# An edge sort taken out of the dense stage, and nearly all edge gathers moved into the dense stages, in a graph network kernel

### Which function is being tuned?

```python
h = relu(layernorm(x))
# layer 1, twice: message = h[src] @ W[l, type], averaged over the edges of one (type, dst),
#                 h' = sum over types at dst + h @ root[l] + bias[l]; relu after the first
xW = einsum('ni,rio->rno', h, W)
seg = etype * N + dst
agg = segment_sum(xW[etype, src], seg) / max(cnt, 1)
h = agg.reshape(R, N, -1).sum(axis=0) + h @ root + bias
x = x + h
# layer 2: graph attention over the same edges, softmax over the edges of a source, 4 heads
h = relu(layernorm(x))
alpha = leaky_relu(e_src[row] + e_dst[col]); alpha = softmax of alpha over equal row
out = x + segment_sum(alpha * (h @ w_gat)[col], row) + bias
```

### Which lines change?

The destination sort becomes a stage of its own inside the setup block, ahead of the first dense stage. In it VectorE keeps the comparisons and moves, ScalarE takes the copy of the values that a stage keeps and the copy back of turned values, and TensorE turns keys and values separately. In both layers the first 97 groups are gathered in the dense stage (30 and 38 kept on chip, the rest spooled) and only the last 3 in the edge stage, all ahead of its scatters. SyncE's queue stores the spool instead of GpSimd's. The remaining list work follows in dense blocks 3 to 11, the products of an edge group are split over two steps of the pipeline, and VectorE copies all results of the first dense stage. Buffers for the source list are allocated later, and the constant work on the attention weights moves into the list work.

```diff
 RB = 8
 NB = 98
 BLK = P * RB
-LATE = [[b for b in range(GA) if b % 5 in (1, 3)], [b for b in range(GA) if b % RING == RING - 1]]
+LATE = [list(range(GA - 3, GA))] * 2
 EARLY = [[b for b in range(GA) if b not in late] for late in LATE]
-KEPT = (20, 36)
+KEPT = (30, 38)
 SPOOL = [len(EARLY[l]) - KEPT[l] for l in range(2)]
-SORT_PIECES = 15
+PUT_AWAY = (KEPT[0] + 5, KEPT[1])
+LIST_ASKS, FIRST_ASK = 8, 3
 BLOCK_PIECES = 6
 BACK = 4
-AHEAD = 3
...
+def sort_stages():
+
+    stages, turned = [], False
+    for what, k in sort_steps():
+        if what == "stage":
+            stages.append([k, turned, None, False])
+            turned = False
+        elif what == "flip":
+            stages[-1][2] = k
+        else:
+            stages[-1][3] = turned = True
+    stages[-1][3] = True
+    return stages
...
-def dst_order(nc, sem, chain_of, ps, ident, dump, K, V, psgn, pstep, key_a, w_a, gat_i, put_i, rel_a, gate_a):
+def dst_sort(nc, sem, ps, ident, K, V, psgn, pstep, key_a, gat_i):
 
     f32, i32 = mybir.dt.float32, mybir.dt.int32
-    ALU = mybir.AluOpType
+    ALU, ACT = mybir.AluOpType, mybir.ActivationFunctionType
+    v = nc.vector
+    bank_k, bank_v = ps[2], ps[3]
+    stages = sort_stages()
+    with ExitStack() as st:
+        m = st.enter_context(nc.sbuf_tensor("n_m", [P, 2, FREE // 2], i32))
+        kept = st.enter_context(nc.sbuf_tensor("n_kept", [P, FREE // 2], f32))
+        keyed, moved, settled, kept_ready = sem("n_keyed"), sem("n_moved"), sem("n_settled"), sem("n_kept_ready")
+        asked, keys_turned, values_turned = sem("n_asked"), sem("n_keys_turned"), sem("n_values_turned")
+
+        def halves(t, k):
+            pairs = t.rearrange("p (b h k) -> p b h k", h=2, k=k)
+            return pairs[:, :, 0, :], pairs[:, :, 1, :]
+
+        def vector(dve):
+            count = [0]
+
+            def new_keys(ins):
+                count[0] += 1
+                ins.then_inc(keyed, 1)
+
+            def settle_keys():
+                dve.wait_ge(keyed, count[0])
+
+            dve.sem_inc(settled, 1)
+            cur, asks, left = FIRST, 0, [n for n, stage in enumerate(stages) if stage[3]]
+            kk = K[cur][:, :].rearrange("p (b h k) -> p b h k", h=2, k=2)
+            new_keys(v.tensor_scalar(kk[:, :, 1, :], kk[:, :, 1, :], -1.0, None, ALU.mult))
+            for n, (k, turned, flip, turn) in enumerate(stages):
+                if turned:
+                    cur = (left[asks] - n + 1) % 2
+                    dve.wait_ge(keys_turned, asks)
+                    new_keys(v.tensor_copy(K[cur][:, :], bank_k[:, :]))
+                ka, kb = halves(K[cur][:, :], k)
+                low, high = halves(K[1 - cur][:, :], k)
+                va, vb = halves(V[:, :], k)
+                swap = m[:, n % 2, :].rearrange("p (b k) -> p b k", k=k)
+                settle_keys()
+                v.tensor_tensor(swap, ka, kb, ALU.is_gt)
+                v.tensor_tensor(low, ka, kb, ALU.min)
+                new_keys(v.tensor_tensor(high, ka, kb, ALU.max))
+                cur = 1 - cur
+                if flip is not None:
+                    settle_keys()
+                    if flip < 8:
+                        q = 1 << flip
+                        kk = K[cur][:, :].rearrange("p (b k) -> p b k", k=4 * q)[:, :, q:3 * q]
+                        new_keys(v.tensor_scalar(kk, kk, -1.0, None, ALU.mult))
+                    else:
+                        if flip == 8:
+                            kk = K[cur][:, :].rearrange("p (b h k) -> p b h k", h=2, k=256)[:, :, 1, :]
+                            new_keys(v.tensor_scalar(kk, kk, -1.0, None, ALU.mult))
+                            settle_keys()
+                        sign = psgn[:, 0:1] if flip == 8 else pstep[:, flip - 9:flip - 8]
+                        new_keys(v.tensor_scalar(K[cur][:, :], K[cur][:, :], sign, None, ALU.mult))
+                if turn:
+                    asks += 1
+                    settle_keys()
+                    dve.sem_inc(asked, 1)
+                dve.wait_ge(kept_ready, n + 1)
+                settle_keys()
+                v.copy_predicated(va, swap, vb).then_inc(moved, 1)
+                dve.wait_ge(moved, n + 1)
+                v.copy_predicated(vb, swap, kept[:, :].rearrange("p (b k) -> p b k", k=k)).then_inc(settled, 1)
+            assert cur == 0
+            dve.wait_ge(keys_turned, asks)
+            take_list(nc, bank_k, key_a, TA)
+            dve.wait_ge(values_turned, asks)
+            take_list(nc, bank_v, gat_i, TA)
+
+        def scalar(act):
+            turns = 0
+            for n, (k, turned, flip, turn) in enumerate(stages):
+                of = V
+                if turned:
+                    turns += 1
+                    of = bank_v
+                    act.wait_ge(values_turned, turns)
+                    nc.scalar.activation(V[:, :], bank_v[:, :], ACT.Copy)
+                else:
+                    act.wait_ge(settled, n + 1)
+                nc.scalar.activation(kept[:, :].rearrange("p (b k) -> p b k", k=k), halves(of[:, :], k)[0],
+                                     ACT.Copy).then_inc(kept_ready, 1)
+
+        def tensor(pe):
+            turns = 0
+            for n, (k, turned, flip, turn) in enumerate(stages):
+                if turn:
+                    turns += 1
+                    pe.wait_ge(asked, turns)
+                    turn_list(nc, bank_k, K[0], ident).then_inc(keys_turned, 1)
+                    pe.wait_ge(settled, n + 2)
+                    turn_list(nc, bank_v, V, ident).then_inc(values_turned, 1)
+
+        yield vector, scalar, tensor
+
...
         def vector(dve):
-            yield from network(nc, dve, compared, asked, turned, K, V, m, dv, psgn, pstep, bank_k, bank_v)
             link = chain_of(dve, step)
-            dve.sem_inc(asked, 1)
-            yield
-            dve.wait_ge(turned, TURNS + 1)
-            take_list(nc, bank_k, key_a, TA)
-            link(take_list(nc, bank_v, gat_a, TA))
-            v.tensor_copy(gat_i[:, :], gat_a[:, :]).then_inc(listed, 1)
-            yield from neighbours_vector(nc, dve, link, asked, turned, TURNS + 1, banks, K[0], up_a, down_a,
+            yield from neighbours_vector(nc, dve, link, asked, turned, 0, banks, K[0], up_a, down_a,
                                          edge_cols, shift_l, shift_r, near)
...
         def tensor(pe):
-            for t in range(TURNS + 1):
-                pe.wait_ge(asked, t + 1)
-                turn_list(nc, bank_k, K[0], ident)
-                turn_list(nc, bank_v, V, ident).then_inc(turned, 1)
-                yield
-            yield from neighbours_tensor(nc, pe, asked, turned, TURNS + 1, banks, ident, edge_cols, shift_l, shift_r)
+            yield from neighbours_tensor(nc, pe, asked, turned, 0, banks, ident, edge_cols, shift_l, shift_r)
...
-        yield gpsimd, vector(nc.vector), tensor(nc.tensor), listed
+        yield vector(nc.vector), tensor(nc.tensor)
...
-def early_rows(nc, pool, layer, table, gat_i, early, grow, spool, kept_gathered, row_gathered, row_stored, started):
+def early_rows(nc, pool, layer, table, gat_i, early, grow, kept_gathered, row_gathered, row_stored, started):
 
     def rows(g, to, done):
+        pool.sem_inc(started, 1)
         for u in range(U):
             t = EARLY[layer][g] * U + u
             nc.gpsimd.indirect_dma_start(to[:, u, :], None, table,
                                          bass.IndirectOffsetOnAxis(ap=gat_i[:, t:t + 1], axis=0)).then_inc(done, 16)
 
-    def put_away(n):
-        pool.wait_ge(row_gathered[n % RING], 16 * U * (n // RING + 1))
-        pool.dma_start(spool[n, :, :, :], grow[n % RING][:, :, :]).then_inc(row_stored[n % RING], 16)
-
     for g in range(KEPT[layer]):
         rows(g, early[:, g * U:(g + 1) * U, :], kept_gathered)
     for n in range(SPOOL[layer]):
         after(pool, row_stored[n % RING], 16 * (n // RING))
-        pool.sem_inc(started, 1)
         rows(KEPT[layer] + n, grow[n % RING], row_gathered[n % RING])
-        if n > 0:
-            put_away(n - 1)
-    put_away(SPOOL[layer] - 1)
     pool.wait_ge(kept_gathered, 16 * U * KEPT[layer])
+
+def put_away(sp, layer, n, grow, spool, row_gathered, row_stored):
+
+    if 0 <= n < SPOOL[layer]:
+        sp.wait_ge(row_gathered[n % RING], 16 * U * (n // RING + 1))
+        sp.dma_start(spool[n, :, :, :], grow[n % RING][:, :, :]).then_inc(row_stored[n % RING], 16)
+
+def all_put_away(sp, layer, row_stored):
+
     for s in range(RING):
-        pool.wait_ge(row_stored[s], 16 * len(range(s, SPOOL[layer], RING)))
+        sp.wait_ge(row_stored[s], 16 * len(range(s, SPOOL[layer], RING)))
 
...
                     if b == NB - 1:
                         sp.wait_ge(*one_before(stored, j, s, 16))
                     sp.dma_start(block_rows(outp, j, s, b), yo[s][:, :, :]).then_inc(stored[s], 16)
-                unrolled(NB, (0, load), (6, store))
+
+                def spool_store(j, s, b):
```

(136 more changed lines are left out.)

59 lines of the change are left out of this document (35 added, 24 removed).

### Where does the old version spend its time?

The page is one execution under the profiler, slowest core; times in us unless marked ns, Lnnn a source line. Parts: engine busy times, 40 slices in busy tenths (PEclk is TensorE's granted clock), DMA queues, the critical chain, the costliest instruction groups (busy, mean ns, idle before and its releaser), DMA issues. The chain is left out here.

```text
span 4964.5 us, 65643 instructions
## 1 busy us (share of the span) xinstructions
PE 2819.0 (57%) x15279; PEld 2418.8 (49%) x15279; DVE 2751.8 (55%) x9136; ACT 1600.3 (32%) x3637; POOL 3339.4 (67%) x2864
## 2 busy tenths in 40 slices
PE   2445664444444456666544544437777777638886
PEld 2445662333333345656333333326666666627775
DVE  8998773333333369997333222314444444388886
ACT  2447882332233211222111111115555555400000
POOL 0005775787777777885777777777777777517776
PEclk8667997777788777888878877865555555569998
DMA  2225883333333368999333343433333333214443
GB/s 94 94 102 188 297 293 50 38 41 52 54 52 52 50 217 294 318 318 347 41 37 35 41 58 54 57 45 98 105 105 102 103 104 105 91 51 153 152 154 112
DMA packets 326810, 590.15 MB, mean 119 GB/s; under 512 B 61535, under 2 KB 166614, under 8 KB 326294
## 3 DMA queue, kind: packets, MB, share of 16 engines
q0 software_dynamic: 184176, 202.56, 22.2%
q1 hardware_dynamic: 127974, 331.22, 20.0%
q10 hardware_dynamic: 14400, 53.48, 2.6%
HBM read 332.21 MB, written 254.80 MB: 118 GB/s over the span
## 5 line engine op out<-in xcount | busy, mean ns | idle before, releaser
L1285 POOL DMA_INDIRECT s_xin<-out,s_gidx x784 | 754.0, 962 | 248.5 <-issue 231.3
L1158 POOL DMA_INDIRECT out<-e_msg,put_i x398 | 623.4, 1566 | 203.4 <-issue 170.6
L1158 POOL DMA_INDIRECT y_scratch<-e_msg,put_i x398 | 622.5, 1564 | 178.1 <-issue 125.8
L1243 PE MATMUL ps<-W,e_CT 128*128 x1600 | 289.4, 336 | 763.4 <-ACT e_CT L1212 763.4
L1237 PE MATMUL ps<-e_Sw,e_hid 128*128 128x512 f32 (+3 forms) x1600 | 524.3, 473 | 238.7 <-issue 154.6
L1243 PEld LDWEIGHTS ps<-W,e_CT 128*128 128x128 f32 x1600 | 245.7, 235 | 800.6 <-issue 800.6
L1492 POOL DMA_INDIRECT out<-g_msg,g_pidx x392 | 387.1, 987 | 251.4 <-issue 246.8
L1189 DVE TENSOR_SCALAR e_Sw<-ps,key_a,w_a 128x512 f32<-128x512 f32 (+3 forms) x800 | 433.3, 604 | 210.3 <-PE ps L1228 210.0
L1237 PEld LDWEIGHTS ps<-e_Sw,e_hid 128*128 128x128 f32 x1600 | 309.9, 205 | 473.7 <-issue 314.3
L1317 DVE TENSOR_TENSOR s_hid<-s_xin,bias_bc 128x1024 f32<-128x1024 f32 x98 | 121.0, 1234 | 511.4 <-DMA s_xin<-out,s_gidx 511.4
L807 POOL DMA_INDIRECT early<-in_x,gat_i x80 | 77.4, 968 | 407.1 <-DVE gat_i L543 383.0
(11 more groups left out here) (291 smaller groups left out, 6909.9 us busy)
## 6 DMA issues: line engine op xcount, KB each, us to landing
d_xin<-in_x SPq DMA_DIRECT2D x98, 512.0 KB, 4.9
y_scratch<-d_yo SPq DMA_DIRECT2D x98, 512.0 KB, 3.7
d_xin<-y_scratch SPq DMA_DIRECT2D x98, 512.0 KB
d_rin<-in_x SPq DMA_DIRECT2D x98, 512.0 KB, 5.5
out<-d_yo ACTq DMA_DIRECT2D x98, 512.0 KB, 6.6
o_scratch<-s_xin SPq DMA_DIRECT2D x98, 256.0 KB, 2.1
g_scratch<-s_gout SPq DMA_DIRECT2D x98, 256.0 KB, 2.9
g_gin<-g_scratch SPq DMA_DIRECT2D x98, 256.0 KB, 2.8
```

Source lines behind the costliest of these rows:

```text
L1158: nc.gpsimd.indirect_dma_start(target, bass.IndirectOffsetOnAxis(ap=put_i[:, t:t + 1], axis=0), msg[b % RING][:, t % U, :], None, compute_ ...
L1243: mm = nc.tensor.matmul(ps[4 + s % 2][:, u * P:(u + 1) * P], CT[s % 2][:, u, :], W[:, layer, bass.ds(rel[u] * D, D)], start=True, stop=True)
L1285: nc.gpsimd.indirect_dma_start(xin[s][:, side * U + u, :], None, rows, bass.IndirectOffsetOnAxis(ap=gidx[s][:, side, u:u + 1], axis=0)).th ...
```

### What were the times without the change?

| What | us |
|---|---|
| median of 3 runs (lowest, highest) | 4968.55 (4958.65, 4970.91) |
| profiled execution's own time; its span | 4966.59; 4964.5 |
| GpSimd waits for the sorted list until | 412 |
| early gathers of the first dense stage, first and last start | 412.1, 736.4 |
| first edge stage, first and last scatter start | 776.5, 1764.7 |
| early gathers of the second dense stage, first and last start | 1776.9, 2317.7 |
| second edge stage, first and last scatter start | 2368.1, 3310.7 |
| busy: PE / VectorE / ScalarE / GpSimd | 2819.0 / 2751.8 / 1600.3 / 3339.4 |
| VectorE busy between 30 and 400 | 367.5 of 370 |
| 16 DMA engines' busy share: 430 to 600; 1776 to 2318; 1000 to 1600 | 0.83; 0.92; 0.38 |

### What did the forecast say?

Pace was set by VectorE in the sort, mixed limits in the dense stages and GpSimd's queue in the edge stages. Terms -290 + 146 + 65 gave about -80 us, hence 4890 us, range 4825 to 4960.

### Faster or slower?

Run time went down by 2.4%.

The changed kernel takes 4849.22 us (median of 4 runs, 4840.03 to 4861.13), the kernel before 4969.73 us (median of 4 runs); the ratio is 0.9761, 95% interval 0.9737 to 0.9786. Forecast were 4890 us, range 4825 to 4960. The profiled execution took 4857.96 us with a span of 4856.1 us, against 4964.5 us before: 108.4 us less.

A forecast was written before the change was run, and what follows sets the result against it.

The forecast's parts named there:

- The edge stages: Both edge stages: 148 and 88 gathers fewer cut 988 to about 812 and 942 to 828 us, 290 us saved.
- The sort by itself: Destination sort: 136 stages at 2 us, 272, plus 43 for turns and flips; gathers start near 355 instead of 412 us.
- The first dense stage: All 98 blocks follow the sort, 545 us, with 388 gathers fitting beneath; first scatter from 776 to about 922 us, +146.
- the 5.2 us a block: First dense stage: pace from 62 blocks between 430 and about 757 us before; 98 blocks take 510 us.
- The second dense stage: Second dense stage: 388 gathers instead of 300 and 59 groups stored instead of 39, +65 us.
- its slow case: Second-dense-stage gathers stay 1.8 us (+125), sort and first dense stage +60, gate waits lose 80: about 5070 us; slower, chance 0.09.
- The split of the products: Edge stages: the reordered products should matter little, since GpSimd paces these stages; no size given.

### Why was the prediction right, and where its sum was off?

The main cause: GpSimd's queue is the limit of the edge stages, and the change takes 148 and 88 gathers out of it, while a dense stage can run them beside its blocks at a lower price, provided that the list of rows is there when the stage begins. Put back between the scatters in the changed kernel, the same gathers make the edge stages 983.8 and 934.8 us long again instead of 825.5 and 831.1, and the whole takes 5070.77 instead of 4849.22 us. Moved alone, in the kernel before, they make the whole 5021.1 us, since gathers that cannot begin before 411 us are started until 943.8 us, 222 us after the last block was loaded. So neither half pays by itself: the sort first without the move is about 96 us slower than the kernel before (it keeps the changed spool and pipeline), the move without it 47 us slower. Both together, with GpSimd still storing the spool, took 4922.05 us, 52 us faster than before; with SyncE storing it the gain is 120 us. So more than half of the gain hangs on who stores the spool. What SyncE's stores would be worth in the kernel before was not tried, and neither were the smaller parts by themselves (the reordered setup, VectorE copying all results of the first dense stage, the number of groups kept on chip).

The time lay inside the range, 41 us below the forecast of 4890. Point by point:

- The edge stages. The forecast took gathers off at 1.27 us each and put 988 to 812 and 942 to 828 us (148 times 1.27 would make 800 of the first; the 12 us on top are not explained). Measured: 825.5 and 831.1, 1.10 and 1.27 us for each gather. Right in mechanism; 16 us too much in size. With fewer gathers between them the scatters more often waited at the gates, and GpSimd's idle time before the first layer's scatters rose from 178.1 to 209.0 us.
- The sort by itself. A stage was put at 2 us and a plain one took 2.02; stages, turns and flips were put at 315 us and took 319, from 17.0 to 336.3 us. That the gathers started at 340.7 and not near 355 us comes from the start of the sort: 355 less 315 leaves 40 us ahead of it, but the first comparison ran at 17.0 us, where the kernel before had it at 29.3. The setup, which the change reorders, had no term in the forecast.
- The first dense stage. Forecast was that all 98 blocks now come after the sort, at 5.2 us each, 510 us and 545 with filling and list work, and that the gathers fit beneath. From the first load at 339.8 us to the last store at 857.9 us it took 518 us. The term mis-sized is the 5.2 us a block: it lets 62 blocks of the kernel before run until about 757 us, but the last of their normalisations started at 737.9 us, which makes 4.97 us a block and 487 for 98. The other 31 us, for filling, list work and the added gathers, are close to the 35 allowed. So the first scatter came 106.1 us later (776.5 to 882.6) and not 146: 14 of the 40 us are the earlier start of the sort, 27 this stage. That the gathers are cheap there was shown by putting 148 of them back: the last gather then started 189 us earlier and the first scatter came 26.5 us earlier, 0.18 us for each gather, where the edge stage paid 158.3 us, 1.07 each.
- The second dense stage. +65 us was forecast and +65.4 measured, but the forecast gave no sum for it: 88 more gathers at the 1.74 us it named would be 153 us, at 1.25 us 110. That the figure came out to a few tenths is luck. What the traces show: from the first gather to the end of the last GpSimd took 541.8 us before and 617.1 after, 75 us more, for 88 more gathers and 39 stores fewer; the first scatter then followed after 40.1 instead of 49.4 us. The forecast named gathers that hold up SyncE's loads only in its slow case, at +125 us. They did: SyncE waited 295.9 us for gathers before it could store them, and TensorE waited 211.8 us for its rows where it had waited 51.3. That is still the cheaper way. With the stores in GpSimd's queue TensorE waited 71.7 us, but the stage was 39.5 us longer and the kernel took 4922.05 us. The spool by SyncE is thus worth 73 us by the medians and 59.6 us in the two dense stages of the profiles, a part that the forecast did not price by itself.
- The split of the products was said to matter little. With one step again the kernel took 4839.33 us, no slower.
- The untouched rest was 5.7 us shorter in the profiled execution. In four further programs, each of the two kernels with one thing changed and the same code in the rest, it was 4.4 to 13.1 us longer, so the sum cannot resolve differences of this size.

Sum of the profiled parts: 106.1 - 162.7 + 65.4 - 111.5 - 5.7 = -108.4 us, against -80 forecast; the medians differ by 120.5 us. The 40 us too many in the first dense stage and the 16 us too few in the edge stages partly made up for each other.

The Trainium skill, page "DMA: Bandwidth & Descriptors", section "SWDGE vs HWDGE vs iDMA", says that plain transfers belong on SyncE or ScalarE and that GpSimd is for the irregular or accumulating ones. The 73 us between the two places of the spool's stores agree with it.

### What carries over to other kernels?

Work that paces one stage can be moved to a stage with other limits, but only if its inputs are ready when that stage begins; look for the start time of the moved work before counting what it frees. Here the early sort was the enabling step, and without the move it cost 96 us more than it gave. When a plain store waits for the results of a slow queue, put it where its wait holds up the least, and count what stands behind it in that queue.

### What did the hardware show that was not expected?

In the second dense stage single gathers take up to 5.79 us instead of 0.94, in the kernel before too, and they do so while VectorE works through the source sort without a gap. From the timeline after:

```profile
2011.23 5.78 POOL L916 DMA_INDIRECT d_grow<-y_scratch,gat_i  x1 [0.30 <-issue]
...
2014.98 1.22 DVE L1115 TENSOR_TENSOR d_rin<-d_rin,d_bsum 128x1024 f32<-128x1024 f32 x1
...
2016.11 1.29 DVE L1127 TENSOR_TENSOR d_yo<-ps,d_rin 128x512 f32<-128x512 f32 x2
...
2017.31 0.42 DVE L267 TENSOR_TENSOR K_c<-K_c 128x256 f32<-128x256 f32 x1
2017.32 5.79 POOL L916 DMA_INDIRECT d_grow<-y_scratch,gat_i  x1 [0.30 <-issue]
```

The gather that starts at 2011.23 us ends at 2017.01 us, inside the two additions that read PSUM. Of the 14 gathers longer than 3 us, 8 end in such an addition and 6 in the one ahead of it (L1115), none in an operation of the sort. When VectorE stood idle, gathers took their normal time again; here it waited 19.65 us for a load that SyncE had not sent:

```profile
1976.45 0.94 POOL L916 DMA_INDIRECT d_grow<-y_scratch,gat_i  x1 [0.30 <-issue]
...
1977.70 0.94 POOL L916 DMA_INDIRECT d_grow<-y_scratch,gat_i  x1 [0.30 <-issue]
...
1983.75 1.23 DVE L1115 TENSOR_TENSOR d_rin<-d_rin,d_bsum 128x1024 f32<-128x1024 f32 x1 [19.65 <-DMA d_rin<-in_x]
```

In the first dense stage, where VectorE takes statistics and copies from PSUM, the 268 gathers to the spool never exceeded 0.967 us. The Trainium skill, page "SBUF — State Buffer", section "SBUF: two separate sides", says that a VectorE operation that takes the port it shares with GpSimd keeps GpSimd from writing the descriptors of its DMAs until it ends. The long gathers beside the sort fit that; which of the sort's operations hold the port was not tried.

The long gathers are not what made the stage 65.4 us longer. At 0.944 us each, 300 gathers would take 283 us and took 420 before (191.1 + 229.2); 388 would take 366 and took 492 after (198.5 + 293.6). The excess is 137 us before and 126 after: it did not grow with the 88 gathers that were added.
